# Bridge between two attention layers: two steps shorter, pair tiles planned by room per step, projection jobs first in each step

**Trace summary.** The page is one execution under the profiler, slowest core; times in us unless marked ns, Lnnn a source line. Parts: engine busy times, 40 slices in busy tenths (PEclk is TensorE's granted clock), DMA queues, the critical chain, the costliest instruction groups (busy, mean ns, idle before and its releaser), DMA issues.

```text
span 973.2 us, 18989 instructions; the slowest of 8 cores (960.4 to 973.2 us)
## 1 busy us (share of the span) xinstructions
PE 911.1 (94%) x7171; PEld 305.9 (31%) x7171; DVE 771.8 (79%) x1984; ACT 626.6 (64%) x834; POOL 335.2 (34%) x373
## 2 busy tenths in 40 slices
PE   3899999999999999999999999999999999999997
PEld 1322333233323333223333344333333222222322
DVE  7686989899888997878877776787888988787653
ACT  3357887888768887678877762155445555556675
POOL 7166453665534665356421112345420001011100
PEclk9667999999988999889999999999999999999998
DMA  4000138120000101001033033315445556463550
GB/s 130 0 1 17 26 34 170 28 37 16 19 11 12 39 13 22 21 22 38 12 87 99 1 86 76 89 28 117 115 113 123 124 129 141 102 164 82 125 134 8
DMA packets 27298, 63.51 MB, mean 65 GB/s; under 512 B 10360, under 2 KB 10708, under 8 KB 27176
## 3 DMA queue, kind: packets, MB, share of 16 engines
q1 hardware_dynamic: 19592, 54.11, 23.9%
q0 software_dynamic: 7616, 8.19, 4.0%
HBM read 60.37 MB, written 1.88 MB: 64 GB/s over the span
## 4 chain that ended last, share of the span: by engine, by line
PE 76%; DVE 13%; ACT 4%; issue 3%; POOL 2%; DMA 0%; SPq 0%; ACTq 0%; DVEq 0%; POOLq 0%
PE P L1178 22%; PE P L1080 13%; PE P L1155 8%; PE P L1203 7%; PE P L1092 6%; DVE maxes L1639 5%; PE P L1133 4%; DVE junk L1662 4%; PE P L1263 3%; PE P L1171 3%; ACT probs L1444 2%; PE P L1138 2%; PE P L1099 2%; PE P L1240 1%; PE P L1225 1%
## 5 line engine op out<-in xcount | busy, mean ns | idle before, releaser
L1444 ACT ACTIVATE probs<-P 128x896 f32<-128x896 f32 (+1 forms) x560 | 478.2, 878 | 215.0 <-PE P L1155 131.5
L1639 DVE TENSOR_REDUCE maxes<-P 128x1 f32<-128x392 f32 (+1 forms) x800 | 400.6, 557 | 71.7 <-PE P L1080 69.9
L1178 PE MATMUL P<-probs,vals 128*17 128x224 f32 (+2 forms) x3112 | 285.8, 440 | 0.2 <-ACT probs L1444 0.2
L1662 DVE CUSTOM_DVE_ANT_1 junk<-P,mstage 112x392 bf16<-112x392 f32 x448 | 232.0, 562 | 55.3 <-PE P L1092 49.6
L1080 PE MATMUL P<-keys,q_stack 24*128 24x392 f16 (+1 forms) x800 | 189.9, 352 | 16.1 <-DVE maxes L1639 7.9
L1080 PEld LDWEIGHTS P<-keys,q_stack 24*128 24x128 f16 (+1 forms) x800 | 57.9, 92 | 235.6 <-DVE maxes L1639 136.1
L1138 PE MATMUL P<-q_two,keys 25*128 25x448 f16 x672 | 125.7, 370 | 0.0
L1092 PE MATMUL P<-keys,q_stack 48*112 48x392 f16 x448 | 94.8, 372 | 11.6 <-DVE maxes L1662 9.1
L1155 PE MATMUL P<-bstage,flip 112*56 112x448 f16 (+1 forms) x616 | 94.3, 389 | 0.0
L870 POOL TENSOR_SCALAR high<-projected,marks 128x448 f16<-128x448 f32 (+1 forms) x33 | 45.5, 1378 | 108.3 <-ACT projected L1466 107.9
L870 POOL TENSOR_SCALAR high<-projected,cst 128x448 f16<-128x448 f32 (+1 forms) x20 | 27.6, 1378 | 158.3 <-ACT projected L1466 158.0
(11 more groups left out here) (175 smaller groups left out, 828.9 us busy)
## 6 DMA issues: line engine op xcount, KB each, us to landing
mstage<-t_bf SPq DMA_DIRECT2D x64, 343.0 KB
bstage<-t_hi SPq DMA_DIRECT2D x12, 514.5 KB
bstage<-t_lo SPq DMA_DIRECT2D x12, 514.5 KB
mstage<-t_back SPq DMA_DIRECT2D x8, 686.0 KB
lone<-t_lone SPq DMA_DIRECT2D x16, 257.2 KB
rwide<-d_rden POOLq DMA_DIRECT2D x12, 224.0 KB
sums<-d_rden POOLq DMA_DIRECT2D x11, 224.0 KB, 5.5
wg<-in_wg POOLq DMA_DIRECT2D x6, 386.0 KB, 4.9
```

The source lines that it names most:

```text
L1178: last = mm(P[32 * h:32 * h + HD + 1, PV, own], table[:, kt, h, :], probs[:, REAL[s] % 3, h, own], start=kt == 0 and part == 0, stop=kt == ...
L1444: A(probs[:, n % 3, 2 * p:2 * p + 2, 0:w], P[:, bank:bank + 2, 0:w], ACT.Exp).then_inc(exp_done, 1)
L1639: V.tensor_reduce(out=maxes0[0:size, unit.i % 2, t, HALVES[r], c:c + 1], in_=P[0:size, bank_of(job), 0:HALF], op=ALU.max, axis=AX.X).then_ ...
L1662: V.tensor_tensor_reduce(out=junk[:, PLAN.nth[job] % 3, 0:KC].rearrange("q (n a) -> q n a", n=W), in0=P[0:QT, bank_of(job), 0:KC].rearrang ...
```

**Starting point.**

| what | value |
|---|---|
| median of runs | 976.66 us |
| profiled execution | 975.0 us, span of the slowest core 973.2 us |
| other cores' spans | 960.4 to 972.0 us |
| busy over the span | TensorE 94%, VectorE 79%, ScalarE 64%, GpSimd 34% |
| chain that ended last | TensorE 76%, VectorE 13%, ScalarE 4% |
| bridge with layer 2's first scores ahead | about 580 to 630 us of the span |

**Computes.**

```python
# x: (2, 128, 56, 56) float32, N = 3136 positions
# layer 1: pooled keys (28 x 28 = 784), 8 heads x 2 mixtures of 8 channels
px = avg_pool_3x3_s2(x)
qt, kt, vt = conv1x1(x, w_qs, b_qs), conv1x1(px, w_qs, b_qs), conv1x1(px, w_vs, b_vs)
attn = softmax(q @ k / 4, axis=keys) * pi          # pi: softmax of the mixture weights
out = conv1x1(attn @ v, w_out) * inv * bn_gamma + bn_beta
x = out + x
# layer 2: full attention, 8 heads x 16 channels, 3136 queries x 3136 keys
xn = (x - mean_c(x)) / sqrt(var_c(x) + 1e-5) * gamma
q, k, v = split(w_qkv @ xn)
sim = q @ k * 0.25 + position_bias                # a table by offset of rows and columns
attn = softmax(sim / 1024 - max(sim / 1024)) * 1024 inside the softmax
x = w_out @ (attn @ v) + x
```

**Patch.**

- The bridge has 14 steps, not 16. The 48 pairs of layer 2's first unit are dealt one after the other from nine steps ahead of the bridge, each step taking two (three from two steps past the last chunk's keys on), and none ahead of its keys.
- In a bridge step the order is: values of layer 1, jobs, pairs, then the turning of maxima. Before, the pairs came ahead of the jobs (but for the first of them).
- The bridge's jobs no longer share the ring of the pairs: they take turns in banks 1 to 3, which the second pass leaves free there.
- The matmuls of line 1099 are one a pair or job for steps up to the eighth of the bridge, and as before after it.
- Layer 2's value projections are copied by ScalarE (without the addition of the bias operand) instead of VectorE. For all of layer 2's projections, those of the last group too, the masked high half is made on ScalarE instead of GpSimd.
- The first pass of the second unit of layer 2 begins one step later, at that of the first unit's second pass; its two query projections move to steps 8 and 9 of the bridge. Value job 2 of layer 2's first group moves to one step ahead of the last chunk's keys, value job 3 to two steps past them. The query projections of two units move by some steps, and the queries' slots change.

```diff
-BRIDGE = 16
+BRIDGE = 14
+BIASED_SLOTS = ((3, 0), (1, 2))
...
-    turn += c[0:2] + a + va + c[2:4] + b + vb + c[4:]
+    spread = left[:2] if not singles and inside else []
+    left = left[len(spread):]
+    turn += c[0:2] + a + spread[:-1] + va + c[2:4] + spread[-1:] + b + vb + c[4:]
+    if END0 <= s < BASE[FIRST1]:
+        return v + jobs + list(doubles) + late
     return turn + left + jobs + late
...
-        return first - (not unit.biased and unit.u > 0), end
+        return first - (not unit.biased and unit.u > 0) + (unit.i == FIRST1 + 1), end
...
+    def room(self, s):
+
+        return 2 if s < END0 - 9 else 2 if s < END0 else 2 if s < self.keys_at(ROWS8 - 1) + 2 else 3
...
-                steps = BASE[FIRST1] - 1 - at
                 for k, what in enumerate(unit.work):
-                    ready = self.keys_at(chunk_of(KROWS * (what[2] + 1) - 1)) + 2
-                    self.pairs[max(at + k * steps // len(unit.work), ready), "a"].append((unit, k, what))
+                    at = max(at, self.keys_at(chunk_of(KROWS * (what[2] + 1) - 1)) + 2)
+                    while len(self.pairs[at, "a"]) == self.room(at):
+                        at += 1
+                    self.pairs[at, "a"].append((unit, k, what))
...
-                at = max(self.keys_at(chunk_of(OWN - 1)), BASE[LAST0 + 5] + 1)
+                at = END0 - 13
+            if i == FIRST1 - 1:
+                at = END0 - 21
...
-                    put(self.keys_at(n) + 1, "b", "v", GROUPS0, m)
+                    late = {2: -1, 3: 2}
+                    put(self.keys_at(ROWS8 - 1) + late[m] if m in late else self.keys_at(n) + 1, "b", "v", GROUPS0, m)
+        for p in range(2):
+            put(END0 + 8 + p, "b", "q", FIRST1 + 1, p)
...
+    if job in PLAN.between:
+        return 1 + PLAN.bridge.index(job) % SIDE
...
-            return job[0:2] in (("q", FIRST1), ("k", GROUPS0))
+            return job[0:2] in (("q", FIRST1), ("q", FIRST1 + 1), ("k", GROUPS0), ("k", GROUPS0 + 1))
...
+                if job in PLAN.between:
+                    n = PLAN.bridge.index(job)
+                    if n >= SIDE:
+                        drained(PLAN.bridge[n - SIDE])
+                    else:
+                        pe.wait_ge(exp_done, EXPS[REAL[END0]])
+                    return
...
-                                keep_warm(WARM_PAIR)
+                                keep_warm(1 if s < END0 + 8 else WARM_PAIR)
...
-                                keep_warm(WARM_JOB)
+                                keep_warm(1 if s < END0 + 8 else WARM_JOB)
...
+            def take_values(job):
+
+                _, group, m = job
+                act.wait_ge(vproj, PLAN.nth[job] + 1)
+                act.wait_ge(cleared, clears(group % 2))
+                for e in range(2):
+                    rows = slice(64 * e, 64 * e + W)
+                    last = A(vals[group % 2][rows, 7 * m:7 * m + 7, :, 0:HD],
+                             P[rows, bank_of(job), 0:448].rearrange("k (a s d) -> k a s d", s=4, d=HD), ACT.Copy)
+                last.then_inc(vals_biased, 1)
...
-                if biased:
-                    for e in range(2):
-                        rows = slice(64 * e, 64 * e + W)
-                        last = with_bias(vals[k][rows, 7 * m:7 * m + 7, :, 0:HD], rows, slice(0, 7))
-                    last.then_inc(vals_made, 1)
-                    return
```

More of the change, by code:

```diff
@@ L111, in __init__ @@
         self.tiles = 28 if self.biased else FULL0 + 1
+        self.slots = BIASED_SLOTS[i % 2]
         if self.biased:
@@ L337, in place_jobs @@
             if i == FIRST1:
-                at = max(self.keys_at(chunk_of(OWN - 1)), BASE[LAST0 + 5] + 1)
+                at = END0 - 13
+            if i == FIRST1 - 1:
+                at = END0 - 21
             for p in range(2 if unit.biased else 1):
-                put(at, "b", "q", i, p)
+                if i != FIRST1 + 1:
+                    put(at, "b", "q", i, p)
             if unit.biased:
@@ L372, in place_jobs @@
             put(steps[k * len(steps) // len(todo)], "b", *job)
+        for s in range(END0, BASE[FIRST1]):
+            self.jobs[s, "b"].sort(key=lambda job: job[0] in "qv" or job[0:2] == ("k", GROUPS0 + 1))
     def turn(self, s):
@@ L387, in number @@
         self.aside = {job for (s, w), jobs in self.jobs.items() if s < 0 for job in jobs if job[0] in ASIDE or job == FIRST_VALUES}
-        self.side = []
+        self.side, self.bridge = [], []
+        self.between = {job for (s, w), jobs in self.jobs.items() if END0 <= s < BASE[FIRST1] for job in jobs if job[0] != "s"}
         self.last_jobs = {job for (s, w), jobs in self.jobs.items() if s >= BASE[-1] for job in jobs}
@@ L416, in add @@
             return
+        if job in self.between:
+            kind = "stack" if job[0] in "qk" else job[0]
+            self.nth[job] = count.get(kind, 0)
+            count[kind] = self.nth[job] + 1
+            self.ring[job] = len(self.order)
+            self.bridge.append(job)
+            return
         if job in self.last_jobs:
@@ L575, in build @@
         high_made, high_between = sem("high_made"), sem("high_between")
-        vproj, vals_made = sem("vproj"), sem("vals_made")
+        vproj, vals_made, vals_biased = sem("vproj"), sem("vals_made"), sem("vals_biased")
         ln_mean, ln_cent, ln_sq, ln_var, ln_own, ln_inv, ln_done = (sem(n) for n in (
@@ L649, in nth_high @@
             n = PLAN.nth[job]
-            early = sum(PLAN.nth[j] <= n for j in PLAN.order if j and between(j))
+            early = sum(PLAN.nth[j] <= n for j in PLAN.nth if between(j))
             return early if between(job) else n + 1 - early
@@ L872, in stack @@
                     unit = UNITS[job[1]]
-                    o = q_stack[:, 2 * (unit.i % 2) + p if unit.biased else unit.slot, 0:width]
+                    o = q_stack[:, unit.slots[p] if unit.biased else unit.slot, 0:width]
                 elif is_biased(group):
@@ L1020, in free, with drained @@
                     return
+                if job in PLAN.between:
[4 more added lines that the diff above has]
+                        pe.wait_ge(exp_done, EXPS[REAL[END0]])
+                    return
                 reuse(PLAN.ring[job] - RING)
             def reuse(n):
-                if n < 0:
-                    return
-                last = PLAN.order[n]
-                if last is None:
-                    return
+                if n >= 0 and PLAN.order[n] is not None:
+                    drained(PLAN.order[n])
+            def drained(last):
                 count = PLAN.nth[last] + 1
@@ L1035, in reuse @@
                 elif last[0] == "v":
-                    pe.wait_ge(vals_made, count)
+                    pe.wait_ge(*((vals_biased, count - GROUPS0) if is_biased(last[1]) else (vals_made, count)))
                 elif last[0] == "s":
@@ L1091, in first_pass1 @@
                     rows = slice(64 * r, 64 * r + 48)
-                    mm(o.rearrange("q (a n) -> q a n", n=W), q_stack[rows, 2 * (unit.i % 2) + p, t * QT:(t + 1) * QT],
+                    mm(o.rearrange("q (a n) -> q a n", n=W), q_stack[rows, unit.slots[p], t * QT:(t + 1) * QT],
                        key_columns(unit.group, p, KROWS * c, KROWS, rows), start=True, stop=True).then_inc(scores_made, 1)
@@ L1121, in scores @@
                         pe.wait_ge(vals_made, 1)
+                if unit.i == FIRST1 and kt == 0:
+                    for k in range(-SIDE, 0):
+                        if bank_of(PLAN.bridge[k]) in (bank, bank + 1):
+                            drained(PLAN.bridge[k])
                 if kt == 0:
@@ L1166, in values @@
                 if kt == 0 and part == 0:
-                    pe.wait_ge(vals_made, PLAN.last("v", lambda j: j[1] == unit.group))
+                    last = PLAN.last("v", lambda j: j[1] == unit.group)
+                    pe.wait_ge(*((vals_biased, last - GROUPS0) if unit.biased else (vals_made, last)))
                     if unit.i:
@@ L1235, in turn_maxima @@
                 bank = bank_of(job)
-                slot = 2 * (i % 2) + p if unit.biased else unit.slot
+                slot = unit.slots[p] if unit.biased else unit.slot
                 o, queries = P[:, bank, 0:unit.width], q_stack[:, slot, 0:unit.width]
@@ L1539, in serve @@
                     take_projection(job)
+                elif job[0] == "v" and is_biased(job[1]):
+                    take_values(job)
                 elif job[0] == "s":
@@ L1711, in place_values @@
             def place_values(job):
-                _, group, m = job
-                biased, k = is_biased(group), group % 2
+                _, group, _ = job
+                k = group % 2
                 dve.wait_ge(vproj, PLAN.nth[job] + 1)
-                dve.wait_ge(cleared, clears(k) if biased else 1)
+                dve.wait_ge(cleared, 1)
                 def with_bias(o, rows, slots):
@@ L1821, in serve @@
                     waiting.append(job)
```

(2 more changed lines are left out.)

**Effect.** Change in run time: +0.46%.

The changed kernel takes 982.63 us (median of 20 runs, 979.34 to 993.03) against 977.28 us of the kernel before in the same 20 rounds. The ratio is 1.0046, with a 95% interval of 1.0028 to 1.0064: slower by about 4.5 us. The forecast was 968 us, 961 to 976. The profiled execution took 981.61 us.

What follows compares the result with a forecast made beforehand. The bridge was taken as bound by TensorE's order and VectorE together: minus 4.3, 3.8 and 3.4, together minus 11.5 us, with about 1 and 2 us given back, net minus 8.5: 968 us, range 961 to 976 (8 in 10).

Steps and rivals of the forecast that it cites:

- Jobs first, banks of their own and fewer added matmuls: Bridge up to the last keys: these, with values off VectorE, shorten it from 24.75 to about 20.5 us, minus 4.3.
- Behind the last keys: Bridge after the last keys: 12 dependent pairs, 24 maxima, 12 us plus a half microsecond against 16.30, minus 3.8.
- The last stretch: Bridge's end: six maxima of the second unit leave, their turning stays, about 2.5 of 5.90 us, minus 3.4.
- the six maxima: Layer 2's first unit: second unit's maxima and their matmuls come in where TensorE is busy, about 1 us given back.
- ScalarE's new copies: Layer 2's first unit: values and high halves, in order with the exponentials on ScalarE, give back an estimated 2 us.
- The way to the other side: Behind the bridge: clock lost, ScalarE's copies delay exponentials, over 12 us back, about 983 us; slower by over 0.5%: 0.08.

**Why the prediction was wrong.**

**The main cause.** At the full clock the changed plan is shorter (44.4 against 49.6 us in the bridge, by the estimate below); the kernel is slower because TensorE drops to 1.2 GHz twice, behind the end of layer 1 and behind the first scores of layer 2. The kernel before spends none of the bridge (from layer 1's last values to layer 2's first scores) and 3.4 us of the unit behind it, layer 2's first, at that level; the changed kernel 6.8 to 13.7 us and 6.8 to 23.9 us. Put back only the order of the bridge's first three steps (pairs of score tiles ahead of the projection jobs) and the three pairs of the second unit in its last step, keep all the rest of the change, and the kernel takes 971.22 us against 977.72, ratio 0.9943 (0.9917 to 0.9969), where the change as made has 1.0046 (1.0028 to 1.0064): 1.0%, some 10 us, hang on these two places.

**The sum from rows.** A microsecond at the lower clock costs 0.38 us here: the bridge of the kernel before with fewer added matmuls took 47.2 us on a core at the full clock and 49.8 us on one with 6.8 us at the lower one. The changed kernel has on average of its cores 10.7 + 14.9 = 25.6 us at the lower clock in bridge and first unit, the kernel before 3.4 us: 22.2 x 0.38 = 8.4 us lost. At the full clock the bridge is shorter, by the core that took 47.0 us with 6.8 us at the lower clock: 47.0 - 2.6 = 44.4 against 49.6 us, 5.2 us gained. The first unit is 0.5 us longer at the full clock (99.8 by the same reckoning against 99.3 us, which every core took when only the bridge's order was changed in the kernel before). Together 3.7 us slower; the two stretches measured 3.6 us more on the mean of the cores, the kernel about 4.5 us. With both places mended they take 144.3 us on the mean, 5.9 less than before, and the kernel took 0.57% less, 5.6 us.

The forecast of the net was 8.5 us faster, so 12.2 us are to be accounted for: 8.4 are the clock, 5.3 the stretch behind the last keys, 1.1 the stretch ahead of them, and layer 2's first unit took 2.5 less than forecast (12.3 with rounding). Even without a fall the kernel would have been some 5 us faster and not 8.5.

**Where the falls come from.** The first comes from the order and, for a smaller part, from the cut of the added matmuls. The new order alone, put into the kernel before, gave 6.4 us at the lower clock in the bridge on the mean of the cores; the cut alone, in the same kernel, 3.4 us; the changed kernel has both, and 10.7 us. The old order in three steps of the changed kernel left 4.3 us, and a bridge of 43.2 to 45.6 us instead of 47.0 to 49.3. What the order does to TensorE shows in the ten us around layer 1's last values: it is busy for 7.92 us instead of 9.36, since jobs at the head of a step wait for ScalarE or VectorE with no pair ahead of them (8.08 us with the order alone, 9.48 with the old order back). But these waits don't decide it alone: with the old order back, four cores fell after ten us with only 0.43 us of waits in them.

The second comes from the end of the bridge. It ended without pairs of the next unit, and two pairs stood ahead of the first scores. With three pairs back in the bridge and one ahead of the scores, the first unit went from 107.2 us, 20.5 us of it at the lower clock, to 98.0 us at the full one, on all eight cores. In the kernel before, the order alone left that unit at the full clock, and the cut alone gave it 3.4 us at the lower one at most, as without the cut.

The Trainium skill, page "TensorE: Matmul & The Clock Gate", Part 1, says that the low level is the default and that recent activity of the engine releases it, and names two states, 1.2 and 2.4 GHz. The traces agree on the two levels: every record of the clock in the eight traces is 1.0 or 0.5. The page's Part 1, "A second HAM failure mode", tells of a kernel whose short waits between groups of matmuls, in a cycle through PSUM banks, made the clock go up and down. The waits seen here ahead of the falls, for a bank or a result, are short too, 0.6 us at most; but by the 0.43 us above and the second fall their sum doesn't say when the clock falls.

**The steps, one by one.**

- Jobs first, banks of their own and fewer added matmuls were to take the stretch up to the last keys from 24.75 to 20.5 us. It took 25.25 us, at a granted clock of 0.83. Counted from layer 1's last values, the last keys were written after 26.6 to 28.8 us for 27.2 before. With the two places mended it was 22.8 us on the three cores at the full clock (24.1 and 25.2 us with 3.4 and 6.8 us at the lower one): 4.5 us for the 4.3 forecast. So with jobs first only from the bridge's fourth step on, the change gave what was forecast of it; jobs first was counted as a gain and is a loss, by the fall that it brings and at the full clock too: alone it made the bridge 0.9 us longer, 50.5 for 49.6 us, by the price of 0.38 us. That the clock would stay at 1.00 was put into the sum without a reason, and this is the step that failed most.
- Behind the last keys 16.3 us were to become 12.5, as only 12 pairs depend on them. They became 17.0. This step was wrong in itself: the plan gives two pairs to a step up to the last keys, so two of the six pairs of the key tile before were left too, 14 pairs and 28 maxima in both kernels, not the 12 that depend on these keys; and the second unit's query projections and a value job lie in the way. Pairs that can't run before their keys leave no backlog to take away, but pairs that could run ahead and aren't planned there do not move either.
- The last stretch, up to layer 2's first scores, was to lose 3.4 us when the six maxima of the second unit left it. It lost 2.4 us (5.90 to 3.50), and this gain was no gain: putting them back cost about 2 us in the bridge and saved 9 in the next unit.
- ScalarE's new copies were to cost 2 us in layer 2's first unit. The sign was wrong: with VectorE and GpSimd doing them (and the added matmuls back), that unit took 101.7 us at the full clock, and about 99.8 us, by the reckoning above, with ScalarE. With the second unit's pairs where they were, it is 98.0 us with ScalarE and 99.3 us in the kernel before, both measured at the full clock. So the copies gained 1.3 us, and the six maxima, forecast at 1 us, cost about 1.8 us, from 98.0 to 99.8.
- The way to the other side was named, at 983 us, and the time came out there (982.63), for the most part by luck. It saw that the clock could fall, but blamed fewer added matmuls and ScalarE's copies (and its "over 12 us" laid on 968 make 980). With all added matmuls back the kernel was not faster, ratio 1.0125 (1.0045 to 1.0206, from four runs only), with 6.8 to 10.2 us at the lower clock in the bridge; with the cut alone in the kernel before it came out even, 0.9993 (0.9967 to 1.0020). A clock of 1.00 in every row of the bridge had been read as safe, and the chance given to slower was 0.08.

Left open: what about the engine's work makes the clock fall. At the second place it can be the 0.75 us of waits in the last 2 us ahead of the scores or the pairs and added matmuls that the end of the bridge lost; TensorE's busy time in ten us differs by only 0.3 us there between a kernel that falls (8.72) and two that don't (9.02 and 9.00). Open too is why the cores of one execution differ so much in it (6.8 to 23.9 us). The same page says in Part 1 that the watch on the engine runs freely and doesn't begin with the kernel; no run here tests that.

**What to carry to other kernels.**

Where the clock reads 1.00 and the engine is full, don't carry that 1.00 into the forecast of another order of the same work: a reordering can cost more at half speed than it saves. Check the granted clock of the stretch and of the one behind it before the rows of work. In an engine that works in order, keep something ready ahead of each job that waits for another engine, above all where one phase ends and its steady stream runs out. And count what is left behind a last dependency from the plan, not from the dependencies.

**What was not expected of the hardware.**

- No wait of TensorE in the ten us ahead of these falls was longer than 0.63 us. With the jobs first in each step, waits of together 1.5 to 2.1 us were followed by up to 13.7 us at half the clock, and by 3.4 to 10.2 us in kernels where three added matmuls, 0.66 us, stood behind every pair of the bridge.
- More added matmuls didn't keep the clock up: in the changed kernel they took the time at the lower clock in the bridge from 10.7 to 7.3 us on the mean of the cores, and they cost 2.4 us of a bridge of 49.6 us at the full clock.
- A microsecond at half the clock cost 0.38 us here and not half a microsecond, in layer 1 (64 cores) as in the bridge (one pair of cores).
- The two falls don't hang together. One core had none in the bridge and 20.5 us at the lower clock in the unit behind it; with the new order alone seven cores had 6.8 us in the bridge and none behind it. In one execution the same unit took 101.7 us on one core and 112.5 us, with 27.3 us at the lower clock, on another.
